# Making the turned one-hot of an edge group on VectorE

## The diff under test

`ohp_ready`, the transposes and the ScalarE copies are gone. SyncE loads the 640 words of each group a second time, as one row copied to all 128 partitions (`ptw`, two buffers), and VectorE compares the low byte of each word with the partition's number, which makes `oht` directly. The words stand in the order of edge within a column, column last, so the byte view `dlw` steps 20 bytes along a column.

```diff
@@ -295,6 +296,8 @@
         o += TW
         assert o <= 5120
         ntab = work[:, 5120:5120 + T * 24].rearrange("p (t k) -> p t k", t=T)
+        ptw = work[:, 6656:6656 + 2 * GRP * P].bitcast(I32).rearrange("p (r e) -> p r e", r=2)
+        dlw = ptw.bitcast(U8).rearrange("p r (n c b) -> p r c n b", c=GRP, b=4)[:, :, :, :, 0]
         gb = work[0:1, 14336:14336 + NGP + 1].bitcast(I32)
         o = 0
         dtab = edge[:, o:o + T * 8].rearrange("p (t k) -> p t k", t=T)
@@ -538,25 +541,39 @@
             def load_edges(r, g):
                 sp.dma_start(pt[:, r, :], groups[g]).then_inc(pt_in[r], 16)
 
+            rows_of = sorted_d.rearrange("(g e) o -> g (e o)", e=GE)
+
+            def load_wide(r, g):
+                sp.dma_start(ptw[:, r, :], (rows_of[g:g + 1] if isinstance(g, int) else rows_of[bass.ds(g, 1)]).to_broadcast([P, GE])).then_inc(ptw_in[r], 16)
+
             def store_unit(r, u):
                 sp.wait_ge(unit_kept, u + 1)
                 sp.dma_start(u_d[u], ubuf[r]).then_inc(unit_out[r], 16)
 
             for r in range(GR):
                 load_edges(r, r)
+            for r in range(2):
+                load_wide(r, r)
             for u in range(HEAD):
                 store_unit(u % 2, u)
             with sp.Fori(0, WITH) as i:
                 for r in range(GR):
                     sp.wait_ge(unpacked, i * GR + (r + 1))
                     load_edges(r, i * GR + (GR + r))
+                    sp.wait_ge(oht_ready, i * GR + (r + 1))
+                    load_wide(r % 2, i * GR + (r + 2))
                     store_unit((r + HEAD) % 2, i * GR + (r + HEAD))
             store_unit((NU - 1) % 2, NU - 1)
             with sp.Fori(WITH, trips) as i:
                 for r in range(GR):
                     sp.wait_ge(unpacked, i * GR + (r + 1))
                     load_edges(r, i * GR + (GR + r))
-
+                    sp.wait_ge(oht_ready, i * GR + (r + 1))
+                    load_wide(r % 2, i * GR + (r + 2))
+
+            for r in range(2):
+                sp.wait_ge(ptw_in[r], trips * 32 + 16)
+                sp.sem_inc(sorting, 1)
             for r in range(2):
                 sp.wait_ge(unit_out[r], 16 * (NU // 2))
             for r in range(GR):
@@ -1390,6 +1407,11 @@
                 dve.tensor_tensor(oh[:, s, :, :], bc(iota[:, :], [P, GRP, P], 1), bc(dlf[:, s, :], [P, GRP, P]),
                                   ALU.is_equal).then_inc(oh_ready, 1)
 
+            def onehot_turned(s, loaded):
+                dve.wait_ge(ptw_in[s], loaded)
+                dve.sem_inc(sorting, 1)
+                dve.tensor_scalar(oht[:, s, :, :], dlw[:, s], gid[:, 0:1], None, ALU.is_equal).then_inc(oht_ready, 1)
+
             def last_bucket(g):
                 return dve.value_load(gb[0:1, bass.ds(g, 1)], min_val=0, max_val=T - 1)
 
@@ -1405,12 +1427,14 @@
             dve.wait_ge(grp_c, GR - 1)
             dve.wait_ge(sum_ready, 2)
             onehot(0)
+            onehot_turned(0, 16)
 
             def group(i, m, units):
                 r = m % 2
                 k = i * (5 * GR) + (5 * m + GR - 1)
                 unpack((m + GR - 1) % GR, i * 16 + (16 * ((m + GR - 1) // GR + 1) + PT0), i * GR + (m + GR - 1))
                 onehot((m + 1) % GR)
+                onehot_turned(1 - r, i * 32 + 16 * ((m + 1) // 2 + 1))
                 bk = last_bucket(i * GR + m)
                 dve.wait_ge(gathered[m], i * (16 * GRP) + (16 * GRP + GA0))
                 dve.wait_ge(dst_ready, i * GR + (m + 1))
@@ -1807,15 +1831,9 @@
             pe.wait_ge(gb_in, 16)
             trips = pe.value_load(gcount[0:1, 0:1], min_val=MINTRIPS, max_val=GTRIPS)
 
-            def turned_edges(s, g, need):
+            def dst_side(r, g, need):
                 bk = pe.value_load(gb[0:1, bass.ds(g + 1, 1)] if not isinstance(g, int) else gb[0:1, g + 1:g + 2], min_val=0, max_val=T - 1)
                 pe.wait_ge(oh_ready, need)
-                for q in range(GRP):
-                    ins = pe.transpose(ps[:, q // 4, (q % 4) * P:(q % 4 + 1) * P], oh[:, s, q, :], ident[:, :])
-                ins.then_inc(ohp_ready, 1)
-                return bk
-
-            def dst_side(r, bk, need):
                 pe.wait_ge(oht_ready, need)
                 for q in range(GRP):
                     ins = pe.matmul(ps[:, 2 + r, q * 8:(q + 1) * 8], oht[:, r, q, :], dtab[:, bass.ds(bk, 1), :],
@@ -1824,10 +1842,9 @@
 
             def group(i, m, units):
                 r = m % 2
-                bk = turned_edges((m + 1) % GR, i * GR + (m + 1), i * GR + (m + 2))
                 if units:
                     down1(i * GR + (m + HEAD), (m + HEAD) % 2, (m + HEAD) % E1)
-                dst_side(1 - r, bk, i * GR + (m + 2))
+                dst_side(1 - r, i * GR + (m + 1), i * GR + (m + 2))
                 if units:
                     up1(i * GR + (m + HEAD + 1), i + 1, m)
                 pe.wait_ge(vals_ready, i * GR + (m + 1 + GR))
@@ -2109,14 +2126,8 @@
             act.wait_ge(gb_in, 16)
             trips = act.value_load(gcount[0:1, 0:1], min_val=MINTRIPS, max_val=GTRIPS)
 
-            def turn(r, need):
-                act.wait_ge(ohp_ready, need)
-                flat = ps[:, 0:2, :].rearrange("p b n -> p (b n)")[:, 0:GRP * P]
-                act.activation(oht[:, r, :, :].rearrange("p c n -> p (c n)"), flat, ACT.Copy).then_inc(oht_ready, 1)
-
             def group(i, m, units):
                 r = m % 2
-                turn(1 - r, i * GR + (m + 2))
                 act.wait_ge(z_ready, i * GR + (m + 1))
                 act.wait_ge(sum_ready, i * GR + (m + 1))
                 act.activation(vals[:, r, :, HF:TW], zt, ACT.Exp).then_inc(ez_ready, 1)
@@ -2124,7 +2135,6 @@
                     u = m + HEAD + 1
                     unit_gelus(i * GR + u, u % 2, u % E1)
 
-            turn(0, 1)
             with act.Fori(0, WITH) as i:
                 for m in range(GR):
                     group(i, m, True)
```

More of the change, by code:

```diff
@@ L9 @@
 U16 = mybir.dt.uint16
+U8 = mybir.dt.uint8
 U32 = mybir.dt.uint32
@@ L353, in build @@
         gathered, GA0 = yg_in, 128 * NB
-        oh_ready = sem("oh_ready"); ohp_ready = sem("ohp_ready"); oht_ready = sem("oht_ready"); dst_ready = sem("dst_ready")
+        oh_ready = sem("oh_ready"); ptw_in = [sem("ptw_in0"), sem("ptw_in1")]; oht_ready = sem("oht_ready"); dst_ready = sem("dst_ready")
         z_ready = sem("z_ready"); ez_ready = sem("ez_ready"); vals_ready = sem("vals_ready"); sum_ready = sem("sum_ready")
@@ L1838, in _ @@
             pe.matmul(ps[:, 4, 0:TW], zeros_b[:, 0:P], zeros_b[:, 0:TW], start=True, stop=True).then_inc(sum_ready, 2)
-            dst_side(0, turned_edges(0, 0, 1), 1)
+            dst_side(0, 0, 1)
             with pe.Fori(0, WITH) as i:
```

## The computation

```python
loops = jnp.arange(M); src = concat([edge_index[0], loops]); dst = concat([edge_index[1], loops])
e = leaky_relu(a_src[src] + a_dst[dst], 0.2)              # 4 heads
ee = exp(e - segment_max(e, dst)[dst])
agg = segment_sum(h[src] * (ee / segment_sum(ee, dst)[dst])[:, :, None], dst) + b_gat
scores = layernorm(agg).reshape(M, 4, 4).mean(1)          # then top 2 and softmax: the weights of the experts
out = sum over the 4 experts of  g * (gelu(x @ W1[e] + b1[e]) @ W2[e] + b2[e])
```

## The kernel as it stood

| what | value |
|---|---|
| time, median of 3 runs (lowest to highest) | 3611.05 us (3606.56 to 3614.27) |
| profiled execution: its own time, and its span | 3606.04 us, 3604.5 us |
| busy over the span: PE, DVE, ACT, POOL | 3004.4, 2157.9, 982.4, 1128.9 us |
| busy from 3048 to 3466 us (418 us): PE, DVE, ACT, POOL | 399.61, 169.70, 279.55, 324.55 us |
| granted TensorE clock and DMA share in that stretch | 0.99, 0.21 |
| transposes (L1814), 325 of them | 51.2 us, 291 ns each |
| copies of the turned one-hot (L2115), 65 of them | 45.8 us, 704 ns each |
| gathers (L741), 320 of them | 338.5 us, 1058 ns each; idle between two mostly 0.30 us |

### Its profile

The page is one execution under the profiler, slowest core; times in us unless marked ns, Lnnn a source line. Parts: engine busy times, 40 slices in busy tenths (PEclk is TensorE's granted clock), DMA queues, the critical chain, the costliest instruction groups (busy, mean ns, idle before and its releaser), DMA issues.

```text
span 3604.5 us, 67242 instructions
## 1 busy us (share of the span) xinstructions
PE 3004.4 (83%) x24256; PEld 2870.7 (80%) x24262; DVE 2157.9 (60%) x3671; ACT 982.4 (27%) x1758; POOL 1128.9 (31%) x1038
## 2 busy tenths in 40 slices
PE   0378798999999998988846998998998997999960
PEld 0377798999999998878846997997998986777750
DVE  7988677752312001132135999999999992444449
ACT  4988311100000002655520000000000004666630
POOL 2000000037777677352330002002002001777740
PEclk9855899999999999998966999998999996999975
DMA  9899998998889896666624886776786752222234
GB/s 365 351 416 422 371 387 320 389 369 293 276 295 289 310 315 219 203 203 180 188 68 165 294 294 239 279 292 227 284 302 218 284 212 25 46 46 46 46 119 140
DMA packets 260060, 881.63 MB, mean 245 GB/s; under 512 B 59097, under 2 KB 125273, under 8 KB 172410
## 3 DMA queue, kind: packets, MB, share of 16 engines
q1 hardware_dynamic: 222714, 838.16, 64.8%
q0 software_dynamic: 31616, 23.40, 3.1%
q10 hardware_dynamic: 5632, 18.89, 1.4%
HBM read 824.26 MB, written 56.58 MB: 244 GB/s over the span
## 4 chain that ended last, share of the span: by engine, by line
PE 54%; issue 12%; DMA 12%; DVE 11%; ACT 7%; SPq 2%; POOL 1%; DVEq 1%; ACTq 0%; PEldq 0%; POOLq 0%
PE ps L1755 15%; PE ps L1598 15%; PE ps L1542 6%; DMA work<-in_adj 6%; DMA work<-in_adjT 4%; PE ps L1796 3%; PE ps L1787 3%; PE ps L1657 3%; PE ps L1645 3%; DVE work L1249 2%; ACT work L1860 2%; PE ps L1821 2%; DVE resid L1477 2%; DMA work<-expert_weights 1%; ACT work L2076 1%
## 5 line engine op out<-in xcount | busy, mean ns | idle before, releaser
L1755 PE MATMUL ps<-feat,work 128*128 x8192 | 938.9, 278 | 59.6 <-DVE work L1249 59.6
L1755 PEld LDWEIGHTS ps<-feat,work 128*128 128x128 f32 x8192 | 935.7, 195 | 63.4 <-issue 63.4
L1249 DVE SCALAR_TENSOR_TENSOR work<-work 128x2048 f32<-128x2048 f32 x256 | 593.7, 2336 | 18.2 <-DMA work<-in_adjT 15.5
L1598 PE MATMUL ps<-feat,work 128*128 (+1 forms) x5120 | 584.1, 278 | 13.1 <-DMA work<-in_adjT 13.1
L1598 PEld LDWEIGHTS ps<-feat,work 128*128 128x128 f32 x5120 | 582.2, 194 | 15.2 <-issue 14.0
L741 POOL DMA_INDIRECT work<-node_table,work x320 | 338.5, 1058 | 411.4 <-DVE work L1385 323.3
L678 POOL DMA_INDIRECT sorted_edges<-gates x384 | 396.4, 1032 | 143.6 <-issue 125.7
L1860 ACT ACTIVATE work<-work 128x2048 f32<-128x2048 f32 x160 | 306.9, 1926 | 324.2 <-DMA work<-in_adj 324.2
L1252 DVE TENSOR_SCALAR work<-work,fac 128x2048 f32<-128x2048 f32 x256 | 372.6, 1497 | 17.8 <-DMA work<-score_factors 17.3
L1542 PE MATMUL ps<-feat,work 128*128 x3072 | 348.3, 277 | 28.6 <-DMA work<-in_adjT 28.6
L1542 PEld LDWEIGHTS ps<-feat,work 128*128 128x128 f32 x3072 | 347.7, 194 | 29.5 <-issue 29.5
(11 more groups left out here) (360 smaller groups left out, 3489.3 us busy)
## 6 DMA issues: line engine op xcount, KB each, us to landing
work<-in_adjT SPq DMA_DIRECT2D x512, 1024.0 KB
work<-in_adj SPq DMA_DIRECT2D x160, 1024.0 KB, 9.8
work<-expert_weights SPq DMA_DIRECT2D x160, 322.0 KB, 3.6
unit_out<-work SPq DMA_DIRECT2D x64, 256.0 KB, 2.1
expert_rows<-zeros_b SPq DMA_DIRECT2D x4, 2560.0 KB, 13.4
work<-expert_rows SPq DMA_DIRECT2D x40, 256.0 KB
expert_out<-work SPq DMA_DIRECT2D x40, 256.0 KB
work<-score_factors ACTq DMA_DIRECT2D x8, 1024.0 KB, 9.9
```

The source lines that it names most:

```text
L1249: dve.scalar_tensor_tensor(at6[r], at6[r], 0.0, prod[s], ALU.is_gt, ALU.mult).then_inc(e_ready, 1)
L1598: return pe.matmul(ps[:, kb + t // 4, (t % 4) * P:(t % 4 + 1) * P], at, featx[:, j, :], start=False, stop=False, skip_group_check=True)
L1755: ins = pe.matmul(ps[:, t // 3, (t % 3) * 129:(t % 3 + 1) * 129], at6[r][:, t * P:(t + 1) * P], feath[:, j, 0:129], start=False, stop=Fals ...
```

## Expected

The prediction took TensorE and ScalarE, waiting on each other in the groups with units, as the bound. Table loads gave 4.7 us, the start cost 2, so about 3 us faster: 3608 us, range 3598 to 3626 us.

## On the chip

Change in run time: -0.24%.

| | before | with the change |
|---|---|---|
| time, median (lowest to highest), 11 runs each | 3611.69 us (3604.34 to 3615.99) | 3602.05 us (3598.77 to 3606.72) |
| ratio, 95% interval | | 0.9976 (0.9967 to 0.9986) |
| span of the profiled execution | 3604.5 us | 3597.9 us |

The account below looks back on a forecast made before the run.

Parts of the forecast that it names:

- the predicted side: Whole kernel: about 3 us faster, called essentially no change; faster by over 0.2% was given 0.29.
- within 0.2%: Whole kernel: the case that the time changes by no more than 0.2% either way, given 0.43.
- the sum: Edge loop: 4.7 us won from table loads less 2 us lost at the loop's start, about 3 us faster.
- the pace of the loop: Groups with feed-forward units: TensorE and ScalarE bind each other, 6.75 us a group, 7.06 us at each trip's first.
- the transposes lie in a gap: Groups with units: transposes and ScalarE copy fill gaps, so removing them buys nothing in three groups of four.
- The table loads: Every fourth group: the copy's 1283 ns table load holds up small matmuls, costing 0.31 us; 15 trips give back 4.7 us.
- The cost at the start: Loop's start: two wide copies stand ahead of the first unit stores, estimated to cost 2 us.
- The new comparison was hidden: VectorE, each group: at most about 817 ns more, falling into the 2.37 us in which it waits for the gather.
- The feared block of GpSimd: All 64 groups: comparison blocks descriptor writing about 0.3 us each, gathers bind, about 3630 us; slower by over 0.2%: 0.28.

## Looking back

### Why the prediction was right, and where its sum was wrong

The measured time, 3602.05 us, lies in the predicted range of 3598 to 3626 us and on the predicted side. But the gain, 9.6 us on the medians (0.24% by the ratio), is three times the predicted 3 us, and "within 0.2%" was put as the likeliest case. The right side was in part luck: the sum priced only the 60 groups with feed-forward units and the loop's start, and with the change in those alone the kernel's ratio was 0.9993 (0.9979 to 1.0006), no difference that can be told from zero.

- **The main cause is the last trip, the four groups without feed-forward units, and the sum had no term for it.** The prediction named the trip, and then read the pace of the loop from the groups with units alone. In those the transposes lie in a gap. In the last trip nothing else fills TensorE: target-side matmuls 2.30 us, sums 2.15, transposes 1.15, ScalarE's copy 0.71 and gaps followed one another, a ring of 6.47 us a group. Without transposes and copy it is 2.11 + 2.15 = 4.27 us, and the trip, up to the last sum, shrank from 30.61 to 23.61 us. With the change in this trip alone the trip took 25.54 us and the kernel's ratio was 0.9979 (0.9967 to 0.9992), against 0.9976 for the whole change.
- **How much of those 7.0 us comes through depends on the gathers, which the prediction didn't see.** The five gathers of a group take 6.5 us with their gaps (1.00 and 0.30 us each), more than the new ring, so in the last trip they bind next, and it counts how far GpSimd has run ahead when the trip starts. With the whole change the last gather's instruction ended 17.47 us into the trip, with the change in the trip alone 18.83 us, and 5.07 instead of 7.0 us were won. In the profiled execution of the change GpSimd gained that lead in two late groups with units which TensorE's lower clock made 2.8 us longer: a group's gathers ended 6.3 us ahead of its second gelu before them and 9.1 us after. With the change in the trip alone the lead at its start was 7.7 us. A side effect helped as well. The four 1 MB loads of the unit results went out 17.9 us into the trip instead of 8.3, behind the wide copies in SyncE's order; issued 10.5 us into it in the changed kernel, they made gathers land late, and the trip took 27.07 us. Issued later in the kernel before, they changed nothing (30.62 us).
- **The table loads were right in mechanism, and in size only where nothing else disturbed the groups.** The prediction put 0.31 us for each trip whose first copy carries a table load, 4.7 us in all. The step from 7.06 to 6.75 us at the trip boundaries came, and 14 boundaries lie in the stretch of 60 groups (14 x 0.31 = 4.3 us). That stretch fell from 402.59 us to 398.54 us in the changed kernel with the loads of the unit results issued earlier, but only to 400.89 us with the change in the 60 groups alone, and to 402.38 us with the change itself. In the profiled execution of the latter, five early groups were 1.3 us longer together: a gather of 1.47 us, four of 1.00 and five gaps of 0.30 make 6.97 us, more than the 6.75 us of a group, VectorE waited for them, and the sums for VectorE's weights. Two late groups were 2.8 us longer, with the granted TensorE clock at 0.66 of full speed in 3412 to 3422 us.
- **The cost at the start was put at 2 us, and its size stays open.** The two wide copies ahead of the first unit store delayed it by some 3.7 us: issuing them took SyncE 0.91 us, and the store behind them landed after 4.86 instead of 2.12 us. But the stage up to the first loop group took 46.50, 50.30 and 49.99 us in the three kernels with these copies in front, and 44.22, 46.33 and 47.67 us in the three without. The means differ by 2.9 us, and the kernels without them by 3.5 us among themselves. The chains that ended last show the store, before and after:

```profile
3030.44 2.12 DMA unit_out<-work
```

```profile
3029.58 4.86 DMA unit_out<-work
```

- **The new comparison was hidden, as predicted, though it took 1357 ns and not at most 817 ns.** The prediction put it into the time in which VectorE waits for the gather. VectorE still waited over 2 us for the gathers behind it in 44 of the 61 groups from 3050 to 3465 us, 1.93 us in the mean, against 2.34 us before.
- **The feared block of GpSimd didn't come.** The prediction's strongest way to a slower kernel, of about 3630 us, was that the new comparison holds up each group's gathers. A gather wholly inside the new comparison took 0.99 us, and the mean went from 1058 to 1048 ns; one that starts early in the old two-input comparison is stretched to 1.47 us, as before. The Trainium skill's page "SBUF — State Buffer", section "Who interferes with whom", says that a VectorE instruction with at most one SBUF input, outside the two-port modes, doesn't contend with GpSimd, and that one with two SBUF inputs contends with a GpSimd instruction that reads SBUF. The 1.47 us agree with the second half, if it is the gather's reading of its row numbers that waits; the 0.99 us agree with the first, but no run here shows in which mode the new comparison ran.

Together: between the two profiled executions the stages differ by +2.28 us (up to the first loop group), -0.21 (60 groups), -7.00 (last trip) and -0.13 us (rest), about -5.1 us in all, at the near end of the measured interval of -11.9 to -5.1 us (0.9967 to 0.9986 of 3611.69 us). With the least disturbed 60 groups (-4.05) and the store's 3.7 us it would be -7.4 us. Which stage holds the rest of the 9.6 us isn't shown.

### What to carry to other kernels

A loop with a tail of another make-up has another bound there: read the chain of waits in every stage that the change touches, however short. Here 4 of 64 groups carried the larger part of the gain, since work that was free in a gap of the main loop was on the ring in the tail. When a ring goes, look at once at what bound just behind it (here the gathers), and at what a longer in-order queue moves: a bulk load among the last gathers made them land late, and a copy in front of a store delayed the store. When a stage differs by some us between single profiled executions, compare kernels in which it is the same before a cause is given for it.

### What was not expected of the hardware

- Comparing 640 bytes that lie 20 bytes apart took 1357 ns for one input, while comparing 640 words with two inputs took 820 ns. The Trainium skill's page "SBUF — State Buffer", section "Door 1: The DMA port swizzle", states 16-byte lines in SBUF and a penalty for each access that crosses to a new one. By that rule a step of 20 bytes pays at every element; the 1357 ns agree, but no run here separates the step from the byte type.
- TensorE ran the last trip at the lower of its two clock levels (1.2 of 2.4 GHz: granted 0.50 before the change), and was busy 21.41 of 25 us there; with the change it was busy for all of 3472 to 3482 us, and the granted clock was still 0.50. The ten target-side matmuls took 2.30 us, against 1.18 us among the units, and the five transposes 1.31 against 0.75 us, so matmul work taken off that ring counted nearly double.
- With the transposes gone, TensorE's granted clock fell once inside the 60 groups, to 0.66 in 3412 to 3422 us, where the kernel before held 1.00; with the change in the 60 groups alone it fell to 0.83 in 3222 to 3232 us. Once the first two of these groups had passed, it did not fall there in the changed kernel with the unit loads earlier, nor in the three kernels that kept the transposes in these groups. Whether the emptier TensorE is the reason wasn't tried. The change, then the kernel before, then the 60 groups alone:

```profile
3412.00:3422.00 10.00, 9.87 (x46) 7.80 (x47) 5.64 (x18) 4.69 (x6) 7.64 (x8) 0.66 0.39 100
```

```profile
3412.00:3422.00 10.00, 9.50 (x72) 8.07 (x72) 3.72 (x16) 7.87 (x11) 7.87 (x8) 1.00 0.17 34
```

```profile
3222.00:3232.00 10.00, 9.11 (x55) 7.70 (x54) 4.38 (x14) 4.74 (x6) 7.82 (x8) 0.83 0.38 97
```
